# Five engine queues in another sequence, and GpSimd's row pass as a product and a sum

**Profiler page.** The page is one execution under the profiler, slowest core; times in us unless marked ns, Lnnn a source line. Parts: engine busy times, 40 slices in busy tenths (PEclk is TensorE's granted clock), DMA queues, the critical chain, the costliest instruction groups (busy, mean ns, idle before and its releaser), DMA issues.

```text
span 144.7 us, 3354 instructions; the slowest of 8 cores (143.6 to 144.7 us)
## 1 busy us (share of the span) xinstructions
PE 123.9 (86%) x1274; PEld 91.9 (63%) x1274; DVE 112.0 (77%) x245; ACT 97.0 (67%) x192; POOL 52.8 (36%) x69
## 2 busy tenths in 40 slices
PE   4902996889999888999999899997868799999992
...
DVE  2157298997899997799989999999957897945411
ACT  3002999978764648999997999898998467650000
POOL 3007826035950008801090547007097287000000
PEclk9995599999999999999999999999999999999999
DMA  4799999999999799400796000100000100001111
GB/s 63 176 268 274 373 260 321 224 421 291 305 236 185 208 253 294 147 0 5 170 270 175 0 2 0 63 5 2 0 5 0 63 5 0 7 0 32 36 32 32
DMA packets 5704, 18.82 MB, mean 130 GB/s; under 512 B 1246, under 2 KB 2142, under 8 KB 4664
## 3 DMA queue, kind: packets, MB, share of 16 engines
...
## 4 chain that ended last, share of the span: by engine, by line
PE 47%; DVE 21%; ACT 11%; issue 8%; POOL 5%; DMA 5%; SPq 1%; DVEq 0%; ACTq 0%; POOLq 0%
PE ps_fill L544 30%; PE ps_fill L765 5%; PE ps_score L652 5%; DMA work<-ctx_in 5%; DVE row_max L965 4%; DVE o_norm L985 3%; ACT values L817 3%; DVE wk_parts L372 3%; DVE wk_parts L382 2%; PE ps_pv L699 2%; ACT work L850 2%; POOL work L1073 2%; PE ps_exp L680 2%; ACT ctx_t L319 1%; POOL w_ternary L406 1%
## 5 line engine op out<-in xcount | busy, mean ns | idle before, releaser
L965 DVE TENSOR_REDUCE row_max<-ps_score 112x2 f32<-112x750 f32 x32 | 29.9, 935 | 3.5 <-PE ps_score L652 3.3
L850 ACT ACTIVATE work<-ps_exp 125x448 f32<-125x448 f32 x48 | 23.2, 547 | 2.3 <-PE ps_exp L680 1.0
L544 PE MATMUL ps_fill<-ctx_t,wk_parts 128*128 128x375 f16 x96 | 17.2, 323 | 1.8 <-DVE wk_parts L467 1.2
L544 PE MATMUL ps_fill<-wv_parts,ctx_t 128*125 128x256 f16 x144 | 18.1, 276 | 0.0
L372 POOL TENSOR_TENSOR wk_parts<-work 125x224 f32<-125x224 f32 x16 | 11.5, 741 | 17.7 <-DVE wk_parts L382 17.0
L868 ACT ACTIVATE x_normed<-w_raw 128x1024 f32<-128x1024 f32 x16 | 16.9, 1055 | 0.1
L391 ACT ACTIVATE w_raw<-w_raw,inverse_scale 128x1024 int32<-128x1024 f32 x15 | 16.9, 1156 | 0.0
L544 PEld LDWEIGHTS ps_fill<-wv_parts,ctx_t 128*125 128x125 f16 x144 | 15.5, 136 | 1.7 <-issue 1.6
L680 PE MATMUL ps_exp<-q_stack,k_stack 100*128 100x224 f16 x96 | 14.3, 262 | 0.9 <-ACT work L850 0.7
L544 PE MATMUL ps_fill<-w_raw,work 128*112 128x256 f16 x128 | 14.1, 273 | 0.0
L544 PEld LDWEIGHTS ps_fill<-w_raw,work 128*112 128x112 f16 x128 | 13.9, 130 | 0.0
...
## 6 DMA issues: line engine op xcount, KB each, us to landing
...
```

Source lines behind the costliest of these rows:

```text
L544: done = pe.matmul(out_ap, left(a, c), right(b, c), start=first and n == 0, stop=last and n == total - 1)
L850: on.activation(probs[:, i % PROBS, :], ps_exp[0:KR, i % 3, 0:2 * NQ], ACT.Exp, scale=EXP_SCALE).then_inc(exp_done, 1)
L965: on.tensor_reduce(row_max[:, c, t, s, 2 * pair:2 * pair + 2], ps_score[0:HQ, :, 0:KH], AX.X, ALU.max) \
```

**Timings so far.**

- time, median of 3 runs: 149.42 us (147.49 to 151.35)
- profiled execution, its own time: 146.53 us
- its span on the slowest core: 144.7 us (cores 143.6 to 144.7)
- busy PE / DVE / ACT / POOL: 123.9 / 112.0 / 97.0 / 52.8 us
- DVE, L372, one fold; L406, a clipping in the end stage: 383 ns; 690 ns
- ACT, L391, one rounding, x15: 1156 ns
- chain that ended last, by engine: PE 47%, DVE 21%, ACT 11%, issue 8%, POOL 5%, DMA 5%

**Task.**

```python
q, c = layer_norm(_layernorm(x), gq, betq), layer_norm(ctx, gkv, betkv)
Q, K, V = q @ Wq + bq, c @ Wk + bk, c @ Wv + bv        # 16 heads of 32
attn = softmax(Q K^T * 32**-0.5)
x = x + tanh(g_x) * (attn V @ Wo + bo)
Wq1, Wq2 = clip(round(W / (mean|W| + 1e-5)), -1, 1)    # for W1 and W2
h = relu(_layernorm(x) @ Wq1.T + b1)
x = x + tanh(g_f) * (h @ Wq2.T + b2)
```

**Change tried.** All five lists have another order. GpSimd's list has 23 folds in place of 16, 10 sums in place of 4, 9 clippings in place of 7 and 6 leading parts of weights in place of 4; VectorE's has 7 folds, 6 sums and 2 clippings fewer, and ScalarE's 2 leading parts fewer. GpSimd's normalization of a block is now x * rstd + (-mean * rstd) in place of (x - mean) * rstd, so it waits for the step (`shift`) in which VectorE makes that second number. The twelve products of `warm.3`, whose results nothing reads, stand at the end of TensorE's list and no longer ahead of `yt.0`. The diff, cut to its core:

```diff
 SP_STEPS
-    ctx.0 cols.0 ctx.1 ctx.2 ctx.3 ctx.4 w.0 x.0 w.1 w.2 w.3 w.4 ff.0 gates.0 w.5 rows.0 ff.1 ff.2 w.6 ff.3 ff.4 qm.0
-    qm.1 qm.2 qm.3 qm.4 qm.5 qm.6 qm.7 qm.8 qm.9 qm.10 qm.11 w.7 ff.5 ff.6 ff.7 km.12 km.13 km.14 km.15 km.16 km.17
+    ctx.0 ctx.1 gates.0 ctx.2 ctx.3 cols.0 ctx.4 x.0 w.0 w.1 w.2 w.3 ff.0 w.4 ff.3 w.5 w.6 ff.1 w.7 ff.2 rows.0 qm.5
+    qm.7 qm.11 qm.1 qm.0 qm.9 qm.6 qm.3 qm.2 ff.4 qm.4 qm.8 qm.10 ff.5 km.18 ff.7 km.13 km.17 km.21 km.15 km.12
+    km.22 km.20 km.14 ff.6 km.19 km.16 km.23 bo.0 b2.0 store.0 store.1 store.2 store.3
...
 PE_STEPS
-    v.11 pv.6 expo.32 expo.33 expo.34 expo.35 mr.3 pv.7 op0.0 thr.1 expo.36 expo.37 expo.38 expo.39 pv.8 expo.40
-    expo.41 expo.42 op0.1 expo.43 expo.44 pv.9 expo.45 expo.46 expo.47 pv.10 pv.11 op0.2 op0.3 op1.0 op1.1 op1.2 op1.3
-    warm.3 yt.0 f1.0 f1.1 f1.2 yt.1 f1.3 f1.4 f1.5 f1.6 f1.7 f2.0 f2.1 f2.2 f2.3
+    expo.39 expo.40 expo.41 expo.42 expo.43 expo.44 pv.9 op0.1 expo.45 expo.46 expo.47 pv.10 pv.11 op1.0 op1.1 op0.2
+    op0.3 op1.2 op1.3 yt.0 f1.0 f1.1 f1.2 yt.1 f1.3 f1.4 f1.5 f1.6 f1.7 f2.0 f2.1 f2.2 f2.3 warm.3
...
 ACT_STEPS
-    norm.0 cx.0 cx.1 cx.2 cx_hi.1 w_hi.0 cx_hi.0 cx.3 cx_hi.3 w_hi.1 norm.1 cx_hi.2 w_hi.2 cx.4 cx.5 w_hi.3 cx_hi.4
-    w_hi.4 cx.6 w_hi.5 cx.7 norm.2 k_hi.0 norm.3 cx_hi.6 w_hi.6 xx.0 k_hi.1 xx.1 k_hi.2 xx.2 tanh.0 xx.3 xx_hi.3
+    norm.0 cx.0 cx_hi.0 cx.1 w_hi.0 cx_hi.1 cx.2 w_hi.1 cx_hi.2 cx.3 norm.1 w_hi.2 cx_hi.3 cx.4 cx.5 cx.6 cx_hi.4
+    cx.7 norm.2 k_hi.0 norm.3 cx_hi.6 w_hi.5 k_hi.1 xx.0 k_hi.2 xx.1 xx.2 xx.3 tanh.0 w_hi.8 xx_hi.3 k_hi.3 q_hi.0
...
 DVE_STEPS
-    pick.0 cols.0 bn.0 bn.1 bn.2 ag.0 shift.0 norm.0 bn.3 bn.4 bn.5 ag.1 shift.1 w_lo.0 bn.6 norm.1 cx_lo.1 w_lo.1
-    cx_lo.0 bn.7 cx_lo.3 w_lo.2 ag.2 w_lo.3 shift.2 cx_hi.5 cx_lo.4 cx_lo.5 w_lo.4 cx_hi.7 k_lo.0 cx_lo.7 cx_lo.6
-    fold.5 max.15 w_lo.14 max.16 top.1 acc.4 max.17 fold.7 fold.6 max.18 fold.8 acc.6 max.19 w_lo.15 fold.10 max.20
-    fold.11 acc.8 acc.11 max.21 acc.5 acc.10 fold.9 fold.12 max.22 take.0 max.23 take.1 top.2 max.24 fold.13 fold.17
-    fold.46 fold.47 take.6 o_lo.6 take.7 op.0 st2.0 o_lo.7 norm2.0 clip.7 op.1 yt_lo.0 st2.1 clip.8
-    f1_hi.0 norm2.1 clip.9 yt_lo.1 f1_hi.1 f1_hi.2 f1_lo.0 f1_lo.1 clip.13 clip.11 clip.12 f1_hi.3 f1_lo.2
+    bn.0 pick.0 bn.1 bn.2 cols.0 ag.0 shift.0 norm.0 bn.5 bn.4 bn.3 ag.1 norm.1 shift.1 cx_lo.0 bn.7 bn.6 ag.2
+    cx_lo.1 w_lo.1 w_lo.0 w_hi.3 cx_lo.3 w_lo.2 w_lo.3 w_hi.4 shift.2 cx_lo.4 w_lo.4 cx_hi.5 cx_hi.7 k_lo.0 cx_lo.7
+    w_lo.14 thr.0 fold.5 max.15 top.1 max.16 fold.6 max.17 fold.1 max.18 max.19 acc.6 w_lo.15 max.20 fold.11 acc.4
+    max.21 max.22 take.0 max.23 take.1 max.24 fold.17 top.2 max.25 fold.18 max.26 acc.17 o_lo.0 max.27 fold.19
+    fold.45 fold.46 fold.47 take.6 o_lo.5 o_lo.6 take.7 op.0 st2.0 o_lo.7 norm2.0 op.1 clip.7 yt_lo.0 st2.1 f1_hi.0
+    norm2.1 f1_hi.1 f1_hi.2 yt_lo.1 f1_lo.0 clip.8 clip.9 f1_lo.1 clip.11 f1_lo.2 clip.15 clip.13 f1_hi.3 clip.12
...
 POOL_STEPS = """
-    pow.0 norm.0 pow.1 norm.1 cx_lo.2 pow.2 xx_hi.1 xx_hi.0 km.0 km.1 km.2 km.3 km.4 km.5 km.6 km.7 km.8 km.9 km.10
-    km.11 w_hi.13 w_hi.12 w_hi.14 fold.0 fold.1 fold.2 fold.4 fold.3 w_hi.15 acc.7 acc.9 round.1 clip.4 fold.15
-    fold.14 fold.21 clip.3 acc.19 acc.22 fold.24 clip.2 fold.28 fold.26 fold.38 fold.36 fold.37 fold.40 fold.44 clip.5
-    clip.6 xb.0 xb.1 pow2.0 x2b.0 pow2.1 clip.14 x2b.1 clip.10
+    pow.0 norm.0 pow.1 norm.1 pow.2 cx_lo.2 xx_hi.0 w_hi.6 xx_hi.1 km.7 w_hi.11 w_hi.9 km.10 km.11 km.5 w_hi.12 km.8
+    km.3 km.0 km.1 w_hi.10 km.4 km.9 km.6 km.2 fold.3 w_hi.15 fold.2 round.1 clip.0 fold.0 clip.2 fold.7 acc.5
+    fold.4 fold.9 fold.10 acc.7 acc.9 acc.11 fold.8 acc.10 acc.8 fold.13 fold.14 fold.12 clip.4 fold.16 fold.15
+    acc.18 clip.3 fold.21 acc.19 clip.1 acc.22 acc.21 fold.24 fold.28 fold.26 fold.25 fold.37 fold.36 fold.38
+    fold.40 fold.44 clip.6 clip.5 xb.0 xb.1 pow2.0 x2b.0 pow2.1 x2b.1 clip.14 clip.10
 """
...
@@ -1069,9 +1069,9 @@
                 elif kind == "norm":
 
                     t = i * TH + 1
-                    pool.wait_ge(power_ready, i + 1)
-                    on.tensor_scalar(ctx_raw[:, t, :], ctx_raw[:, t, :], mean_var[0:KR, t, 0:1], rstd[0:KR, 1, t:t + 1],
-                                     ALU.subtract, ALU.mult).then_inc(ctx_normed[1], 1)
+                    pool.wait_ge(norm_ready, i + 1)
+                    on.tensor_scalar(ctx_raw[:, t, :], ctx_raw[:, t, :], rstd[0:KR, 1, t:t + 1], rstd[0:KR, 2, t:t + 1],
+                                     ALU.mult, ALU.add).then_inc(ctx_normed[1], 1)
                 elif kind == "fold":
```

More of the change, by code:

```diff
@@ L58 @@
 SP_STEPS = """
-    ctx.0 cols.0 ctx.1 ctx.2 ctx.3 ctx.4 w.0 x.0 w.1 w.2 w.3 w.4 ff.0 gates.0 w.5 rows.0 ff.1 ff.2 w.6 ff.3 ff.4 qm.0
-    qm.1 qm.2 qm.3 qm.4 qm.5 qm.6 qm.7 qm.8 qm.9 qm.10 qm.11 w.7 ff.5 ff.6 ff.7 km.12 km.13 km.14 km.15 km.16 km.17
-    km.18 km.19 km.20 km.21 km.22 km.23 bo.0 b2.0 store.0 store.1 store.2 store.3
+    ctx.0 ctx.1 gates.0 ctx.2 ctx.3 cols.0 ctx.4 x.0 w.0 w.1 w.2 w.3 ff.0 w.4 ff.3 w.5 w.6 ff.1 w.7 ff.2 rows.0 qm.5
+    qm.7 qm.11 qm.1 qm.0 qm.9 qm.6 qm.3 qm.2 ff.4 qm.4 qm.8 qm.10 ff.5 km.18 ff.7 km.13 km.17 km.21 km.15 km.12
@@ L69 @@
-    expo.11 score.19 v.4 score.20 expo.12 v.5 score.21 expo.13 v.6 score.22 expo.14 expo.15 pv.2 score.23 expo.16
-    expo.17 v.7 expo.18 expo.19 score.24 expo.20 pv.3 mr.2 score.25 expo.21 pv.4 score.26 expo.22 expo.23 score.27 v.8
-    score.28 v.9 expo.24 expo.25 score.29 expo.26 expo.27 expo.28 score.30 expo.29 pv.5 v.10 expo.30 expo.31 score.31
-    v.11 pv.6 expo.32 expo.33 expo.34 expo.35 mr.3 pv.7 op0.0 thr.1 expo.36 expo.37 expo.38 expo.39 pv.8 expo.40
-    expo.41 expo.42 op0.1 expo.43 expo.44 pv.9 expo.45 expo.46 expo.47 pv.10 pv.11 op0.2 op0.3 op1.0 op1.1 op1.2 op1.3
@@ L74 @@
-    warm.3 yt.0 f1.0 f1.1 f1.2 yt.1 f1.3 f1.4 f1.5 f1.6 f1.7 f2.0 f2.1 f2.2 f2.3
+    warm.0 cx.0 cx.1 cx.2 cx.3 warm.1 cx.4 cx.5 cx.6 cx.7 k.0 k.1 k.2 k.3 xx.0 k.4 k.5 xx.1 xx.2 xx.3 gate.0 k.6 k.7
+    q.0 q.1 score.0 q.2 score.1 q.3 score.2 k.8 k.9 score.3 k.10 score.4 k.11 score.5 k.12 score.6 k.13 score.7
+    score.8 k.14 score.9 k.15 score.10 v.0 score.11 mr.0 v.1 score.12 expo.0 expo.1 expo.2 score.13 expo.3 expo.4
+    thr.0 expo.5 score.14 v.2 expo.6 score.15 expo.7 v.3 score.16 pv.0 score.17 pv.1 score.18 expo.8 expo.9 expo.10
@@ new lines @@
+    mr.1 score.19 v.4 score.20 expo.11 v.5 expo.12 score.21 expo.13 expo.14 v.6 score.22 pv.2 score.23 expo.15
+    expo.16 expo.17 v.7 score.24 expo.18 expo.19 expo.20 pv.3 score.25 mr.2 expo.21 expo.22 expo.23 score.26 pv.4
+    score.27 v.8 score.28 expo.24 v.9 expo.25 expo.26 expo.27 score.29 v.10 score.30 pv.5 expo.28 expo.29 expo.30
+    v.11 score.31 expo.31 expo.32 pv.6 pv.7 expo.33 expo.34 expo.35 mr.3 op0.0 thr.1 expo.36 expo.37 expo.38 pv.8
+    expo.39 expo.40 expo.41 expo.42 expo.43 expo.44 pv.9 op0.1 expo.45 expo.46 expo.47 pv.10 pv.11 op1.0 op1.1 op0.2
@@ L75 @@
+    op0.3 op1.2 op1.3 yt.0 f1.0 f1.1 f1.2 yt.1 f1.3 f1.4 f1.5 f1.6 f1.7 f2.0 f2.1 f2.2 f2.3 warm.3
 """
 ACT_STEPS = """
-    norm.0 cx.0 cx.1 cx.2 cx_hi.1 w_hi.0 cx_hi.0 cx.3 cx_hi.3 w_hi.1 norm.1 cx_hi.2 w_hi.2 cx.4 cx.5 w_hi.3 cx_hi.4
-    w_hi.4 cx.6 w_hi.5 cx.7 norm.2 k_hi.0 norm.3 cx_hi.6 w_hi.6 xx.0 k_hi.1 xx.1 k_hi.2 xx.2 tanh.0 xx.3 xx_hi.3
-    w_hi.9 k_hi.3 sum.0 q_hi.0 sum.1 q_hi.1 q_hi.2 sum.2 sum.3 q_hi.3 k_hi.4 sum.4 k_hi.5 sum.5 k_hi.6 sum.6 k_hi.7
-    sum.7 mr.0 v.0 expo.0 expo.1 expo.2 expo.3 expo.4 expo.5 round.0 sum.8 round.2 v.1 expo.6 expo.7 round.5 expo.8
@@ L82 @@
[L82 to L86, removed]
@@ L87 @@
-    f1.5 f1.6 f1.7
+    norm.0 cx.0 cx_hi.0 cx.1 w_hi.0 cx_hi.1 cx.2 w_hi.1 cx_hi.2 cx.3 norm.1 w_hi.2 cx_hi.3 cx.4 cx.5 cx.6 cx_hi.4
+    cx.7 norm.2 k_hi.0 norm.3 cx_hi.6 w_hi.5 k_hi.1 xx.0 k_hi.2 xx.1 xx.2 xx.3 tanh.0 w_hi.8 xx_hi.3 k_hi.3 q_hi.0
+    q_hi.1 sum.0 q_hi.2 q_hi.3 sum.1 k_hi.4 sum.2 k_hi.5 w_hi.13 sum.3 k_hi.6 sum.4 sum.5 sum.6 k_hi.7 sum.7 mr.0
+    sum.8 v.0 expo.0 expo.1 expo.2 expo.3 expo.4 sum.9 expo.5 expo.6 round.0 expo.7 round.2 v.1 round.7 expo.8
+    expo.9 expo.10 round.4 mr.1 expo.11 sum.10 round.6 expo.12 v.2 expo.13 expo.14 round.5 expo.15 expo.16 expo.17
@@ L88 @@
+    o.0 sum.11 expo.18 expo.19 expo.20 v.3 mr.2 round.3 expo.21 expo.22 expo.23 sum.12 expo.24 sum.13 expo.25 sum.14
+    expo.26 expo.27 sum.15 expo.28 expo.29 v.4 expo.30 v.5 expo.31 expo.32 o.1 expo.33 expo.34 expo.35 mr.3 o.2 o.3
+    expo.36 expo.37 expo.38 expo.39 expo.40 expo.41 expo.42 o.4 expo.43 round.11 expo.44 expo.45 expo.46 expo.47 o.5
+    round.10 round.14 o.6 round.9 o.7 round.8 yt.0 round.13 f1.0 round.12 f1.1 f1.2 yt.1 round.15 f1.3 f1.4 f1.5
+    f1.6 f1.7
 """
 DVE_STEPS = """
-    pick.0 cols.0 bn.0 bn.1 bn.2 ag.0 shift.0 norm.0 bn.3 bn.4 bn.5 ag.1 shift.1 w_lo.0 bn.6 norm.1 cx_lo.1 w_lo.1
@@ L92 @@
-    cx_lo.0 bn.7 cx_lo.3 w_lo.2 ag.2 w_lo.3 shift.2 cx_hi.5 cx_lo.4 cx_lo.5 w_lo.4 cx_hi.7 k_lo.0 cx_lo.7 cx_lo.6
```

(4 more changed lines are left out.)

8 lines of the change are left out of this document (7 added, 1 removed).

**Predicted.** TensorE carries most of the time, so its idle time bounds the gain: 1.2 + 2.1 + 0.4 = 3.7 us off 146.5 us, with something lost in slower folds, gives 143.8 us, range 141.0 to 147.8.

**After the run.** The edit cost 5.0% of the run time.

The changed kernel took 156.38 us (median of 5, 154.07 to 163.78) against 147.49 us before (median of 5, 146.62 to 151.35). The ratio of comparable executions is 1.050, 95% interval 1.042 to 1.058: it is 5% slower.

The account below looks back on a forecast made before the run.

Parts of the forecast that it names:

- head 1.2: Before the first and the query's transposes: a shorter GpSimd row pass and two ScalarE leading parts moved to VectorE give 1.2 us.
- middle 2.1: Middle: 6.4 us of steps leave VectorE for GpSimd (11.8 us there); a third, 2.1 us, reaches the end.
- end 0.4: End stage: twelve unused products of 0.83 us leave the way of the first transpose; about 0.4 us were truly waited for.
- slower folds on GpSimd: Loss set against the gains: something lost in slower folds that products wait for, no size given in the prediction.
- The bound: Whole kernel: TensorE carries most time, VectorE is tighter late in the exponentials; only TensorE's idle time can be given back.
- the row pass only 0.6 net: Head: GpSimd's row pass, 2198 ns, set beside 689 ns for a similar step; of 1.5 us some 0.9 is lost again.
- ScalarE's lighter list: Ahead of the query's transposes: ScalarE, leading the chain, drops three leading parts of about 0.6 us each; VectorE takes two.
- The slow side: First exponential waits for key-stack moves now behind GpSimd's weight parts, some 7 of 11 us: 150.8 us, given little weight.
- The chance of 0.06 for slower: Whole kernel: chance 0.06 of slower by over 2%, beside 0.55 faster by over 2% and 0.39 within 2%.

**Why the prediction was wrong.**

The forecast was 143.8 us: 146.5, less gains of 3.7 (head 1.2, middle 2.1, end 0.4), plus 1.0 for slower folds on GpSimd, a term that had no working. The kernel became 5.0% slower (interval 4.2 to 5.8%).

**The main cause.** Steps of GpSimd hold steps of VectorE that work between SBUF tensors and start behind them, and the new order puts them side by side on the path. With GpSimd's seven clippings of the first feed-forward matrix cut to one column each and nothing else changed on the path, the ratio to before fell from 1.050 to 1.017 and the mean core from 149.7 to 146.3 us. That is 3.4 of the 5.8 us by which the mean core grew; in the profiled executions 0.7 of it stand ahead of the keys, where there is no clipping, so the cut itself accounts for 2.5 us at least. Putting back only the order of the end stage took 3.5 us off, 2.7 of them behind the place from which it was put back. The two overlap, since 1.7 us of the first and 1.4 of the second lie in the same stretch from the tenth value product to the first output addition.

**The bound.** "What the change can give back is the idle time of TensorE", with VectorE the tighter engine late on. Right about who was tight; it did not ask what makes VectorE's steps longer.

**The head, 1.2 us.** The row pass fell from 2198 to 980 ns, where 689 had been assumed, and put alone into the kernel before it made the mean core 1.1 us faster (ratio 0.991, interval 0.985 to 0.996). That this is close to 1.2 is in part luck: the forecast gave the row pass only 0.6 net and took the rest from ScalarE's lighter list, which no run tried alone. In the changed kernel the fourth transpose is 2.8 us earlier, and then all of it is lost, because GpSimd now takes the power of the query's normalization (4.46 us on most cores, 1.08 before) ahead of a trailing part of the context for which TensorE's key products wait. With these two steps swapped back the ratio was 1.035 in place of 1.050, the mean core 1.7 us faster, and the keys were ready at 31.1 us in place of 33.2, as early as with the new row pass alone. The forecast read the diff at this place for the row pass and passed over the swap. Why the power takes four times as long was not tested; that VectorE's unbroken run of steps beside it holds GpSimd is the likely reading.

**The middle, 2.1 us: the step that failed.** The forecast took 13 folds and sums and two clippings off VectorE as 6.4 us won, of which a third should reach the end, and priced them at 11.8 us on GpSimd, which was idle enough. GpSimd had the time, and VectorE did not get the 6.4 us: its busy time on the page rose from 112.0 to 113.1 us, as the folds that it kept went from 383 to 508 ns. What its instructions took beyond the shortest of their kind rose from 2.5 to 8.8 us a core. Between the keys and the tenth value product the mean core lost 2.3 us where 2.1 were to be gained. From the thirteenth to the twenty-first score product alone it lost 1.7, of which 0.7 came back when the clippings were cut. The slower folds on GpSimd, for which the forecast set 1.0 us aside, cost TensorE 0.2 us a core of direct waiting.

**The end, 0.4 us.** Taking twelve unused products off the path was counted as a gain. From the first output addition to the fourth feed-forward step, where it was to show, the mean core took 11.6 us in place of 11.0, and from the tenth value product on it lost 3.1 us. Two steps that split the attention output were moved beside GpSimd's two residual additions and took 1.27 and 1.33 us where they had taken 0.33 and 0.39. Whether the removal of the unused products cost anything by itself was not tried alone.

**The clock.** The forecast has no word on it. The kernel before had no half-clock time after 19 us on any core; the changed one has 6.4 us a core, at places that differ from core to core, and the slowest core counts. With the idle patches filled by unused products that time fell to 0.9 us; the mean core gained 0.5 us and the slowest 1.3. So the clock is little of the mean, if the unused products cost nothing themselves. The slowest core lay 1.3 us above the mean before, 2.9 in the changed kernel and 2.1 with the idle patches filled. But in the run with the clippings cut it lay 2.0 above, with half-clock time of 7.7 us, and that kernel was 3.4 us faster: this loss is separate from the clock, and that the extra spread is the clock's is not shown.

**The slow side.** That the first exponential would come to wait for the moves of the key stack did not happen: it began 0.4 us later than before on core 4, as did the score product ahead of it. Later, TensorE waited 0.8 to 1.1 us ahead of the twenty-fifth exponential on five cores; with the old DMA order that wait was gone and the time stayed about where it was (ratio 1.045, interval 1.038 to 1.053). The chance of 0.06 for slower had only this one mechanism behind it.

**What stays open.** The gains of the edits overlap and do not add: end stage and swap together gave 146.0 us for the mean core, no better than the end stage alone at 146.2, where 144.5 was expected; both rest on two executions each. Some 2 us against the old kernel, 3 against it with the new row pass, are not given to a cause. In the profiled executions part of them lies in the head, whose start differs from run to run, and part between the thirteenth and the twenty-first score product.
